# A prologue reordered: products of ones on TensorE, a first q stack of one batch, the up table loaded later

## The chip, the cores and the metric

One core of one Trainium2 chip. The metric is the device time of one execution in microseconds (us); the figure for a kernel is the median of its runs.

## The reference

A layer of cross attention and a feed-forward block, both with a residual and a layernorm ahead; 8 batches of 112 tokens of width 256, a context of 375 tokens of width 192, 16 heads of 16.

```python
def attention(query, key_value):          # query = layernorm(x)
    q = (query @ Wq + bq).reshape(B, Nq, H, D).transpose(0, 2, 1, 3)
    k, v = ...                            # the same from key_value with Wk, bk and Wv, bv
    attn = jnp.einsum('bhqd,bhkd->bhqk', q, k) * scale
    attn = softmax(clip(attn, -CLAMP, CLAMP))
    return jnp.einsum('bhqk,bhkd->bqhd', attn, v).reshape(B, Nq, Cq) @ Wo + bo

def ffn(x):                               # x = layernorm(x)
    h = x @ W_exp + b_exp                 # 256 -> 1024
    h = butterfly(h, up_weights)          # 10 stages, each mixes pairs of the 1024
    h = gelu(h + up_bias)
    h = butterfly(h, down_weights)
    return h @ W_con + b_con + down_bias

x = x + attention(layernorm(x), ctx)
x = x + ffn(layernorm(x))
```

## The kernel before

**Weights.** The butterflies act on the weights, not on the tokens: a table of factors is folded into W_exp (for up) and W_con (for down), and the tokens then see two dense products. The seven low stages of a butterfly are products of table rows, built by GpSimd in six multiplications of doubling size (`low_stages`, line 1322, the operation on line 1341); TensorE multiplies the result into the weights (`low_up`, 8 products), ScalarE copies each out (`keep_up`), and the three high stages are element products on GpSimd over 1024 columns (`high_stage`, lines 1357 to 1366).

**q and k in three bf16 parts.** Queries and keys are cut into three bf16 parts each (high, middle, low) and stacked on 96 partitions, so that one bf16 product gives the score of a head to about float32. For each group of q and each half of k: TensorE projects (`project_q`, L385; `project_k`, L309), ScalarE takes the high part (`q_high`, L696; `k_high`, L668), VectorE the rest (`q_rest`, L989; `k_rest_of`, L901, L907), ScalarE the middle part (`q_mid`, L703; `k_mid`, L674), VectorE or GpSimd the low part (`q_low`, L996, L1319; `k_low`, L913, L1313). Transfers from SBUF to SBUF then lay the parts into the stacks: `stack_k` on SyncE (L231) and `stack_q` (L195), six for each batch of keys and six for each stack of queries, 3 of the high part, 2 of the middle, 1 of the low. The q groups n = 0 to 5 are three token groups (batches 0 and 1, 2 to 4, 5 to 7) times two halves of the channels; the stacks are these three.

**Batches.** For each batch, 8 pairs of heads are scored for their row maxima (`score_pair`, L332, read by `pair_max` on VectorE, L921), the maxima are transposed (`transpose_maxima`, L338) and written by ScalarE as another row of the stacks (`row_of_maxima`, L709), and the scores are computed once more, transposed, with the maximum taken off by a selector row (`selectors` on GpSimd, L1371). Then exp, and the product with v. The step of batch b runs the pairs of batch b + 1 and the projections of batch b + 2 between its own work. The low part of the keys of batch b + 2 is cut by GpSimd between two products of a high stage: two `k_low` in each of the six calls of `high_stage`.

**Order.** Every engine's order is written out by hand, and semaphores join them. The prologue of TensorE: keys of batch 0, transposes of the first tokens, the first q groups, v and keys of batch 1, then the 8 pairs of batch 0 (`score_pair(0, p)`) with q groups 2 to 5, v of batch 1 and `low_up` between them, then the maxima of batch 0. The ones that the change touches:

```python
# TensorE, lines 443 to 452
            project_v(1, (2,), JB)
            score_pair(0, 6)
            pe.wait_ge(S["wexp_in"], 16)
            pe.wait_ge(S["low_up"], LOW - 1)
            pe.wait_ge(S["qr_done"], 5)
            low_up(0)
            pe.wait_ge(S["qr_done"], 6)
            low_up(1)
            score_pair(0, 7)
            low_up(2)
```

GpSimd's prologue (lines 1381 to 1405) is: rstd of the first layernorm; a wait for all normalised tiles (`ln_done`); a wait for the table (`up_in`); `low_stages`; `k_low` and `q_low` of groups 2 and 3; `selectors`; `q_low` of groups 4 and 5; then a wait for `u_done`, all eight `keep_up`; then `high_stage`, six times. ScalarE issues the loads of the weights before its first operation, the table last (L663).

Of the kernel before, what the change touches and what calls it, by code (L numbers as in the profile page):

```python
# [7 lines left out]
BF16 = mybir.dt.bfloat16  # L8
# [34 lines left out]
Q_STACKS = Q_TOKENS  # L43
# [4 lines left out]
def program(nc, x, ctx, wq, bq, wk, wv, wo, bo, wexp, fu, fd, cu, cd, upb, wcon, bcon, dbias,  # L48
            ident, ones_row, identb, out):
    es = ExitStack()  # L50
    with es:
# [19 lines left out]
        def sem(name):  # L71
# [75 lines left out]
        ltot, isnan, ones = sb("ltot", [P, 1]), sb("isnan", [P, 1]), sb("ones", [P, 1])  # L147
        gelu_of_one = sb("gelu_of_one", [1, 1])
# [3 lines left out]
            x_in0 x_in1 ctx_in0 ctx_in1 ctx_in2 wq_in wk_in wv_in ident_in identb_in up_in wexp_in cu_in down_in wcon_in misc_in  # L152
            dve_set sel_done sel_in ln_stats ln_rstd ln_done xt_ready xt_done xt_turned q_ready qh_done qr_done qm_done ql_done
            q_in0 q_in1 q_in2 mean_col kst_in0 kst_in1 kst_in2
# [9 lines left out]
        q_in = [S["q_in0"], S["q_in1"], S["q_in2"]]  # L164
# [10 lines left out]
        def parts_of_q(part, n):  # L175

            first, many = Q_STACKS[n]
            return q_place[part][:, 2 * NQ * first:2 * NQ * (first + many)].rearrange("p (m t) -> p m t", m=2)
# [7 lines left out]
        def rest_of_q(n):  # L186

            mg, k = n % 2, Q_TOKENS[n // 2][1]
            return (psum[:, RINGB[mg], :] if n < 2 else q32[:, mg, :])[:, 0:k * NQ]
# [32 lines left out]
        def _(sp):  # L222
# [31 lines left out]
            stack_k(1, 1)  # L254
            sp.wait_ge(S["kl_done"], 4)
# [3 lines left out]
            for part in range(3):  # L259
                stack_q(sp, 1, part)  # L260
# [6 lines left out]
            for b in range(NB - 2):  # L267
# [11 lines left out]
                if b == 1:  # L279
                    sp.wait_ge(S["ql_done"], 6)  # L280
                    for part in range(3):
                        stack_q(sp, 2, part)
# [19 lines left out]
        def _(pe):  # L302
# [123 lines left out]
            pe.wait_ge(S["ql_done"], 1)  # L426
            project_q(2)
            pe.wait_ge(S["v_done"], 2)
            score_pair(0, 1)
            pe.wait_ge(S["ql_done"], 2)  # L430
            project_q(3)
            score_pair(0, 2)
            pe.wait_ge(S["k_done"], 3)
            project_v(1, (0, 1), OB)
            score_pair(0, 3)
            pe.wait_ge(S["qr_done"], 3)
            project_q(4)
            score_pair(0, 4)
            pe.wait_ge(S["qr_done"], 4)
            project_q(5)  # L440
            score_pair(0, 5)
            pe.wait_ge(S["k_done"], 4)
            project_v(1, (2,), JB)
            score_pair(0, 6)
# [3 lines left out]
            low_up(0)  # L448
            pe.wait_ge(S["qr_done"], 6)
# [55 lines left out]
            def step(b):  # L505
# [12 lines left out]
                for n in (1, 2):  # L518
                    if b + 1 == Q_STACKS[n][0]:
                        pe.wait_ge(q_in[n], 16 * SLOTS)  # L520
# [132 lines left out]
        def _(act):  # L653
# [5 lines left out]
            act.dma_start(bq_sb[:, :], bq).then_inc(S["wq_in"], 16)  # L659
# [3 lines left out]
            act.dma_start(table[:, 0:TW], fu).then_inc(S["up_in"], 16)  # L663
# [28 lines left out]
            def q_high(n):  # L692
# [3 lines left out]
                af(parts_of_q(0, n // 2)[:, mg, :], psum[:, RINGB[mg], 0:k * NQ], ACT.Identity,  # L696
                   bias=bq_sb[:, mg:mg + 1]).then_inc(S["qh_done"], 1)

            def q_mid(n):
# [3 lines left out]
                af(parts_of_q(1, n // 2)[:, mg, :], rest_of_q(n), ACT.Copy).then_inc(S["qm_done"], 1)  # L703
# [157 lines left out]
        def _(dve):  # L861

            dve.memset(psum[:, OB, :], 1.0).then_inc(S["o_taken"], 1)
# [121 lines left out]
            def q_rest(n):  # L985
# [3 lines left out]
                dve.scalar_tensor_tensor(out=rest_of_q(n), in0=psum[:, RINGB[mg], 0:k * NQ], scalar=bq_sb[:, mg:mg + 1],  # L989
                                         in1=parts_of_q(0, n // 2)[:, mg, :],  # L990
                                         op0=ALU.add, op1=ALU.subtract).then_inc(S["qr_done"], 1)

            def q_low(n):

                dve.wait_ge(S["qm_done"], n + 1)
                dve.tensor_tensor(parts_of_q(2, n // 2)[:, n % 2, :], rest_of_q(n), parts_of_q(1, n // 2)[:, n % 2, :],  # L996
# [58 lines left out]
            k_rest_of(2, OB)  # L1055
            pair_max(0)
            k_rest_of(3, JB)
            pair_max(1)
            q_rest(2)
            pair_max(2)  # L1060
            q_rest(3)
            pair_max(3)
            pair_max(4)
            dve.wait_ge(S["ql_done"], 3)
            q_rest(4)
            pair_max(5)
            dve.wait_ge(S["ql_done"], 4)
            q_rest(5)
            pair_max(6)
# [220 lines left out]
        def _(pool):  # L1290
# [25 lines left out]
            def q_low(n):  # L1316

                pool.wait_ge(S["qm_done"], n + 1)
                tt(parts_of_q(2, n // 2)[:, n % 2, :], rest_of_q(n), parts_of_q(1, n // 2)[:, n % 2, :],  # L1319
# [65 lines left out]
            pool.wait_ge(S["up_in"], 16)  # L1385
            low_stages(False, "low_up")
# [161 lines left out]
```

## Time and profile before

| | |
|---|---|
| median of 3 runs | 198.28 us (196.84, 198.28, 199.68) |
| profiled execution | 199.34 us, its span 197.5 us |
| mean granted TensorE clock | 0.991 |
| busy share of the span | PE 92%, VectorE (DVE) 70%, GpSimd (POOL) 66%, ScalarE (ACT) 62% |
| transfers | 22.72 MB in 14176 packets |

The span runs from the first to the last instruction; the time of an execution is a little longer than its span. PE is TensorE, PEld its weight loads, SP is SyncE; a "q" behind an engine's name (ACTq, SPq) is its queue, where transfers are issued. L309 is line 309 of the kernel. Instructions that follow one another and are alike are merged into one row with their count.

### The profile page before, as it was taken

The page shows a single profiled execution, that of the slowest core. Times are in us where ns is not written, and L with a number is a line of the kernel's source. Part 1 is how long each engine was busy: PE and PEld are TensorE (multiplying, and loading weights), DVE is VectorE, ACT ScalarE, POOL GpSimd, SP SyncE. Part 2 cuts the span into 40 slices and gives each one's busy share as a digit, 9 for nine tenths or more (in the row PEclk, how much of TensorE's full clock was granted, in tenths as well). Part 3 has the DMA queues.
Part 4 walks back from the last instruction along what each step waited for, and adds up shares of the span by engine and source line. Part 5 has one row for each costly group of instructions (what it writes and reads, how often), then busy time and mean ns, then how long its engine had stood idle before and what let it go on. Part 6 is the DMA issues. An engine that isn't in the chain of part 4 may idle for free.

```text
span 197.5 us, 4743 instructions
## 1 busy us (share of the span) xinstructions
PE 181.8 (92%) x1842; PEld 139.7 (71%) x1842; DVE 137.3 (70%) x310; ACT 121.5 (62%) x243; POOL 129.7 (66%) x106
## 2 busy tenths in 40 slices
PE   0799599889999999999999999998998999999994
PEld 0476376557768668677677676876586997899994
DVE  6668268577488789689788886998959987551110
ACT  0355244765876875875958858889695689970000
POOL 0104949659999999999999999899702540065000
PEclk9999789999999999999999999999999999999999
DMA  6969988887708929719238065000000000001011
GB/s 179 296 216 251 323 203 227 131 226 217 163 2 206 240 73 252 254 44 219 73 96 186 20 161 136 5 0 5 5 0 0 3 0 0 0 0 56 27 53 53
DMA packets 14176, 22.72 MB, mean 115 GB/s; under 512 B 2274, under 2 KB 12132, under 8 KB 13860
## 3 DMA queue, kind: packets, MB, share of 16 engines
q1 hardware_dynamic: 12768, 20.23, 40.5%
q10 hardware_dynamic: 1380, 2.14, 3.7%
q8 instruction: 14, 0.23, 0.5%
q14 instruction: 14, 0.11, 0.2%
HBM read 8.87 MB, written 0.92 MB: 50 GB/s over the span
## 4 chain that ended last, share of the span: by engine, by line
POOL 50%; PE 30%; DVE 7%; DMA 5%; issue 4%; SPq 3%; ACT 1%; POOLq 0%; DVEq 0%; ACTq 0%
PE psum L633 10%; PE psum L617 8%; POOL xn L1357 6%; POOL xnT L1358 6%; POOL tmp L1360 6%; POOL k_part L1313 5%; POOL wcon_sb L1366 4%; POOL u_sb L1364 4%; POOL wcon_sb L1364 4%; POOL u_sb L1366 3%; PE psum L385 3%; POOL u_sb L1363 3%; POOL wcon_sb L1363 3%; PE psum L309 3%; DMA ctx_sb<-in_ctx 2%
## 5 line engine op out<-in xcount | busy, mean ns | idle before, releaser
L921 DVE TENSOR_REDUCE negmax<-psum 112x2 f32<-112x750 f32 x64 | 58.0, 931 | 17.8 <-PE psum L332 15.8
L767 ACT ACTIVATE probs<-psum 128x448 f32<-128x448 f32 (+1 forms) x90 | 45.3, 545 | 10.9 <-PE psum L351 10.0
L332 PE MATMUL psum<-kst,qst 96*112 96x375 bf16 x128 | 31.4, 328 | 3.1 <-DMA qst<-q_all 2.3
L309 PE MATMUL psum<-ctx_sb,wk_sb 96*128 96x375 f32 (+1 forms) x64 | 26.6, 529 | 6.2 <-DMA ctx_sb<-in_ctx 6.2
L351 PEld LDWEIGHTS psum<-qst,kst 112*128 112x128 bf16 x384 | 22.8, 97 | 13.0 <-ACT probs L767 4.8
L351 PE MATMUL psum<-qst,kst 112*128 112x112 bf16 x384 | 30.4, 213 | 0.9 <-ACT probs L767 0.6
L367 PE MATMUL psum<-probs,v_sb 128*17 128x113 f32 (+1 forms) x768 | 25.6, 262 | 0.4 <-ACT probs L769 0.2
L321 PE MATMUL psum<-wv_sb,ctx_sb 96*128 96x256 f32 (+3 forms) x96 | 23.3, 380 | 0.1
L617 PE MATMUL psum<-x1T,wup 128*128 128x384 f32 (+1 forms) x96 | 21.3, 373 | 0.5 <-DVE x1T L1241 0.5
L332 PEld LDWEIGHTS psum<-kst,qst 96*112 96x112 bf16 x128 | 13.7, 131 | 10.6 <-DMA qst<-q_all 2.9
L633 PE MATMUL psum<-wdn,hid_up 128*128 128x256 f32 x112 | 19.8, 280 | 0.0
L321 PEld LDWEIGHTS psum<-wv_sb,ctx_sb 96*128 96x128 f32 (+3 forms) x96 | 17.5, 187 | 2.8 <-DVE k_rest L901 0.5
L617 PEld LDWEIGHTS psum<-x1T,wup 128*128 128x128 f32 x96 | 17.1, 188 | 3.4 <-DVE x1T L1241 0.7
L367 PEld LDWEIGHTS psum<-probs,v_sb 128*17 128x17 f32 (+1 forms) x768 | 16.4, 97 | 4.0 <-ACT probs L769 1.1
L309 PEld LDWEIGHTS psum<-ctx_sb,wk_sb 96*128 96x128 f32 (+1 forms) x64 | 12.2, 208 | 10.0 <-issue 7.3
L633 PEld LDWEIGHTS psum<-wdn,hid_up 128*128 128x128 f32 x112 | 17.2, 187 | 0.1
L633 PE MATMUL psum<-wdn,hid_low 128*128 128x256 f32 x56 | 15.6, 279 | 0.0
L1462 POOL TENSOR_TENSOR x_sb<-x,bcon_sb 128x256 f32<-128x256 f32 x7 | 5.9, 873 | 14.2 <-DVE hid_low L1250 14.2
L1250 DVE TENSOR_TENSOR hid_low<-whole,hid_up 128x384 fp32r<-128x384 f32 (+1 forms) x16 | 11.2, 709 | 5.6 <-ACT hid_up L854 5.4
L709 ACT ACTIVATE qst<-psum 16x896 bf16<-16x896 bf16 x16 | 13.9, 903 | 0.5 <-PE psum L338 0.3
L1285 DVE TENSOR_TENSOR x_sb<-psum,x_sb 128x256 f32<-128x256 f32 x7 | 3.0, 425 | 14.7 <-PE psum L633 14.7
L668 ACT ACTIVATE k_part<-psum 128x375 bf16<-128x375 f32 x14 | 6.8, 485 | 9.9 <-PE psum L309 9.9
(126 smaller groups left out, 327.6 us busy)
## 6 DMA issues: line engine op xcount, KB each, us to landing
kst<-k_part SPq DMA_DIRECT2D x42, 192.0 KB, 3.8
ctx_sb<-in_ctx SPq DMA_DIRECT2D x8, 281.2 KB, 4.7
qst<-q_all SPq DMA_DIRECT2D x12, 168.0 KB, 3.8
kst<-probs SPq DMA_DIRECT2D x6, 192.0 KB, 4.4
wexp_sb<-in_wexp SPq DMA_DIRECT2D x1, 1028.0 KB, 6.5
wcon_sb<-in_wcon SPq DMA_DIRECT2D x1, 1024.0 KB, 7.2
table<-in_fu ACTq DMA_DIRECT2D x1, 1016.0 KB, 8.9
table<-in_fd SPq DMA_DIRECT2D x1, 1016.0 KB, 7.3
```

The costliest lines, as they stand in the source:

```text
L309: last = mm(psum[:, bank, 0:NKV], wk_sb[0:k, kc, mg, :], ctx_sb[b % 3][0:k, kc, :], start=(kc == 0), stop=(kc == 1))
L321: last = mm(psum[0:m, bank, n * C:(n + 1) * C], ctx_sb[b % 3][0:k, kc, first:first + m], wv_sb[0:k, kc, :], start=(kc == 0), stop=(kc == 1))
L332: last = mm(psum[0:NQ, MAXB[p % 2] + m, 0:NKV], queries(b)[0:SROW, h, :], kst[0:SROW, b % 3, h, 0:NKV], start=True, stop=True)
L351: last = mm(block_of_scores(b, s)[:, j, :], kst[0:KROWS, b % 3, h, P * c:P * c + P], queries(b)[0:KROWS, h, :], start=True, stop=True)
L367: last = mm(psum[32 * j:32 * j + VW, bank, col:col + QW], v_sb[b % 3][0:n, c, GH * g + j, :], probs[0:n, s % 6, j, :], start=(c == 0), sto ...
L617: last = mm(psum[:, hidden_bank(task), 0:n * P], wup[a][:, kc, j * P:(j + 1) * P], x1T[b][:, kc, t0 * P:(t0 + n) * P], start=(m == 0 and k ...
L633: last = mm(psum[:, out_bank(t), 0:C], hid[a][half][:, j, (t - t0) * P:(t - t0 + 1) * P], wdn[b][:, j, :], start=(j == 0 and m == 0), stop ...
L709: af(queries(b)[SROW:KROWS, 8 * half:8 * half + 8, :], maxima_t(b, SROW, H).unsqueeze(1).to_broadcast([H, 8, NQ]), ACT.Copy).then_inc(S["r ...
L767: af(probs[0:m, s % 6, :, 0:NQ], block_of_scores(b, s)[0:m], ACT.Exp).then_inc(S["exp_done"], 1)
L921: dve.tensor_reduce(negmax[:, 2 * p:2 * p + 2, 0], psum[0:NQ, bank:bank + 2, 0:NKV], AX.X, ALU.max, negate=True).then_inc(S["s_done"], 1)
L1364: done(tt(x0, t[0], t[1], ALU.add))
L1366: done(tt(x1_, x1_, t[2], ALU.add))
```

## The change

Five things are done. (1) TensorE multiplies a tile of ones by itself twelve times before its first wait for data; the products go to a bank that nothing reads before it is written again. (2) q's first stack, of batches 0 and 1, becomes two of one batch each; the parts of the first q group are laid out by batch for it. The second of them is stacked by SyncE between two parts of the keys of batch 1. (3) TensorE transposes the first tokens inside the second key projection, and q groups 2 and 3 are projected ahead of the first pair; `score_pair(0, 6)` goes behind `low_up(0)`. (4) ScalarE and VectorE take k and q operations of the prologue in another order; the high parts of q's first stack and, behind them, the up table are issued on ScalarE's queue ahead of `q_mid(0)`. (5) GpSimd does the selectors first after `ln_done`, then `k_low` and `q_low` of groups 2 and 3, and `low_stages` behind these.

```diff
-Q_STACKS = Q_TOKENS
+Q_STACKS = [(0, 1), (1, 1), (2, 3), (5, 3)]
...
+        ones_b = sb("ones_b", [P, P], BF16)
...
         def stack_q(queue, n, part):
+            first, many = Q_STACKS[n]
+            source = q_place[part][:, 2 * NQ * first:2 * NQ * (first + many)].rearrange("p (m t) -> p m t", m=2)
             for s in range(SLOTS):
                 if Q_PART[s] == part:
-                    queue.dma_start(q_stacks[n][s:SROW:SLOTS, :, :],
-                                    parts_of_q(part, n)[:, :, :]).then_inc(q_in[n], 16)
+                    queue.dma_start(q_stacks[n][s:SROW:SLOTS, :, :], source[:, :, :]).then_inc(q_in[n], 16)
...
             sp.wait_ge(S["km_done"], 4)
             stack_k(1, 1)
+            for part in range(3):
+                stack_q(sp, 1, part)
             sp.wait_ge(S["kl_done"], 4)
             stack_k(1, 2)
...
+            def keep_busy(n):
+                for _ in range(n):
+                    mm(psum[:, 1, :].rearrange("p (a r) -> p a r", a=4), ones_b[:, :],
+                       ones_b[:, :].unsqueeze(1).to_broadcast([P, 4, P]), start=True, stop=True)
+            pe.wait_ge(S["warm"], 1)
+            keep_busy(12)
             pe.wait_ge(S["dve_set"], 1)
             pe.wait_ge(S["wk_in"], 32)
             pe.wait_ge(ctx_in[0], 16)
+            def first_x():
+                pe.wait_ge(S["ident_in"], 16)
+                transpose_x(0)
             project_k(0, 0, JB)
-            pe.wait_ge(S["ident_in"], 16)
-            transpose_x(0)
-            project_k(0, 1, 3)
-            pe.wait_ge(S["wq_in"], 32)
+            project_k(0, 1, 3, between=first_x)
+            pe.wait_ge(S["wq_in"], 16)
             pe.wait_ge(S["xt_done"], 1)
             project_q(0)
...
+            pe.wait_ge(S["xt_turned"], 1)
+            pe.wait_ge(S["xt_done"], 2)
+            pe.wait_ge(S["ql_done"], 1)
+            project_q(2)
+            pe.wait_ge(S["ql_done"], 2)
+            project_q(3)
             pe.wait_ge(S["q_in0"], 16 * SLOTS)
             pe.wait_ge(kst_in[0], 16 * SLOTS)
-            pe.wait_ge(S["xt_turned"], 1)
             pe.wait_ge(S["xt_done"], 3)
             score_pair(0, 0)
...
             pe.wait_ge(S["k_done"], 4)
             project_v(1, (2,), JB)
-            score_pair(0, 6)
+            score_pair(0, 5)
             pe.wait_ge(S["wexp_in"], 16)
             pe.wait_ge(S["low_up"], LOW - 1)
             pe.wait_ge(S["qr_done"], 5)
             low_up(0)
+            score_pair(0, 6)
             pe.wait_ge(S["qr_done"], 6)
             low_up(1)
             score_pair(0, 7)
...
-            act.dma_start(table[:, 0:TW], fu).then_inc(S["up_in"], 16)
...
             k_high(0, JB)
             copy_x(0)
+            k_high(1, 3)
             k_mid(0, JB)
-            k_high(1, 3)
+            act.wait_ge(S["bq_in"], 16)
+            q_high(0)
             k_mid(1, 3)
-            act.wait_ge(S["wq_in"], 32)
-            q_high(0)
             q_high(1)
+            act.wait_ge(S["qh_done"], 2)
+            stack_q(act, 0, 0)
+            act.dma_start(table[:, 0:TW], fu).then_inc(S["up_in"], 16)
             q_mid(0)
             q_mid(1)
-            act.wait_ge(S["qh_done"], 2)
-            stack_q(act, 0, 0)
...
             first_stats(1, (4,))
+            k_rest_in_bank(1, 3)
             k_low(0, JB)
-            k_rest_in_bank(1, 3)
-            first_stats(1, (5,))
+            first_stats(1, (5, 6))
             k_low(1, 3)
             q_rest(0)
-            first_stats(1, (6,))
             q_rest(1)
...
             pool.wait_ge(S["ln_done"], TILES)
-            pool.wait_ge(S["up_in"], 16)
-            low_stages(False, "low_up")
+            pool.wait_ge(S["identb_in"], 16)
+            selectors(0)
+            pool.wait_ge(S["sel_done"], 1)
+            selectors(1)
+            pool.wait_ge(S["sel_done"], 2)
             k_low(2)
             k_low(3)
             pool.wait_ge(S["kl_done"], 4)
             q_low(2)
             q_low(3)
             pool.wait_ge(S["ql_done"], 4)
-            pool.wait_ge(S["identb_in"], 16)
-            selectors(0)
-            pool.wait_ge(S["sel_done"], 1)
-            selectors(1)
-            pool.wait_ge(S["sel_done"], 2)
+            pool.wait_ge(S["up_in"], 16)
+            low_stages(False, "low_up")
             q_low(4)
             q_low(5)
```

VectorE's order between the q groups and the pairs of batch 0 follows the new order of TensorE: `q_rest(2)` stands before `pair_max(0)`, `q_rest(3)` behind it, `q_rest(4)` behind `pair_max(3)` and `q_rest(5)` behind `pair_max(4)`.

## Rows read from the trace of the kernel before

**Rows 1.** The chain that ended last, its share of the span by engine.

```profile
POOL 50%; PE 30%; DVE 7%; DMA 5%; issue 4%; SPq 3%; ACT 1%; POOLq 0%; DVEq 0%; ACTq 0%
```

**Rows 2.** Busy time by stretch (PE, PEld, DVE, ACT, POOL), granted clock, DMA, GB/s.

```profile
22.00:23.00 1.00, 0.20 (x1) 0.20 (x2) 0.00 (x0) 0.00 (x0) 0.92 (x2) 0.64 0.83 321
...
25.00:26.00 1.00, 1.00 (x4) 0.48 (x3) 0.11 (x1) 0.09 (x1) 0.42 (x1) 0.66 1.13 243
```

**Rows 3.** Timeline of TensorE: start, us, operation, [idle before, what ended it].

```profile
6.18 2.84 PE L309 MATMUL psum<-ctx_sb,wk_sb 96*128 96x375 f32 x4 [6.18 <-DMA ctx_sb<-in_ctx]
...
16.22 1.43 PE L309 MATMUL psum<-ctx_sb,wk_sb 96*128 96x375 f32 x4
...
22.80 0.88 PE L332 MATMUL psum<-kst,qst 96*112 96x375 bf16 x2 [2.29 <-DMA qst<-q_all]
23.47 2.40 PE L385 MATMUL psum<-xnT,wq_sb 128*128 128x336 f32 x4
...
26.03 1.29 PE L385 MATMUL psum<-xnT,wq_sb 128*128 128x336 f32 x4
...
33.62 1.35 PE L393 MATMUL psum<-wexp_sb,low_a 128*128 128x257 f32 x4
34.81 0.48 PE L332 MATMUL psum<-kst,qst 96*112 96x375 bf16 x2
```

**Rows 4.** Timeline of GpSimd, prologue, and one row of the down table's products.

```profile
18.83 0.25 POOL L1341 TENSOR_TENSOR low_b<-table 128x32 f32<-128x32 f32 x1 [1.82 <-DVE xn L885]
...
22.22 2.34 POOL L1341 TENSOR_TENSOR low_a<-low_b,table 128x1024 f32<-128x1024 f32 x1
24.52 0.90 POOL L1313 TENSOR_TENSOR probs<-k_rest,probs 128x375 bf16<-128x375 f32 x1
...
30.67 5.55 POOL L1371 COPY kst<-identb_sb 16x3072 bf16<-16x3072 bf16 x2
36.30 1.60 POOL L1319 TENSOR_TENSOR q_all<-q,q_all 128x336 bf16<-128x336 f32 x2
41.58 1.91 POOL L1357 TENSOR_TENSOR xn<-u_sb,cu_sb 128x1028 f32<-128x1028 f32 x1 [3.69 <-issue]
...
128.80 2.15 POOL L1341 TENSOR_TENSOR low_a<-low_b,table 128x1024 f32<-128x1024 f32 x1
```

**Rows 5.** Timelines of ScalarE, its queue, and VectorE, prologue.

```profile
4.41 0.59 ACTq L663 DMA_DIRECT2D table<-in_fu  x1
...
12.31 0.48 ACT L668 ACTIVATE k_part<-psum 128x375 bf16<-128x375 f32 x1 [1.43 <-PE psum L309]
...
13.79 0.78 ACT L696 ACTIVATE q_all<-psum,bq_sb 128x224 bf16<-128x224 f32 x2
14.88 0.36 ACT L703 ACTIVATE q_all<-psum 128x224 bf16<-128x224 f32 x1 [0.31 <-DVE psum L989]
15.77 2.01 ACTq L195 DMA_DIRECT2D qst<-q_all  x3
...
15.64 0.91 DVE L996 TENSOR_TENSOR q_all<-psum,q_all 128x224 bf16<-128x224 f32 x2
17.04 1.71 DVE L885 TENSOR_SCALAR xn<-x_sb,agg,rstd 128x256 f32<-128x256 f32 x5 [0.49 <-POOL rstd L1307]
...
35.33 0.94 DVE L921 TENSOR_REDUCE negmax<-psum 112x2 f32<-112x750 f32 x1 [0.27 <-PE psum L332]
```

**Rows 6.** Transfers up to 60 us: count, KB each, us from issue to landing.

```profile
table<-in_fu ACTq DMA_DIRECT2D x1, 1016.0 KB, 8.9
...
ident_sb<-in_ident ACTq DMA_DIRECT2D x1, 64.0 KB, 6.9
```

**Rows 7.** Later batches: `k_low` on GpSimd, first pairs on TensorE.

```profile
117.79 0.85 POOL L1313 TENSOR_TENSOR k_part<-k_rest,k_part 128x375 bf16<-128x375 f32 x1
...
122.34 0.48 PE L332 MATMUL psum<-kst,qst 96*112 96x375 bf16 x2
...
81.40 0.53 PE L332 MATMUL psum<-kst,qst 96*112 96x375 bf16 x2 [0.28 <-DMA kst<-k_part]
```

More of the change, by code:

```diff
@@ L151, in program @@
         S = {n: sem(n) for n in """
-            x_in0 x_in1 ctx_in0 ctx_in1 ctx_in2 wq_in wk_in wv_in ident_in identb_in up_in wexp_in cu_in down_in wcon_in misc_in
-            dve_set sel_done sel_in ln_stats ln_rstd ln_done xt_ready xt_done xt_turned q_ready qh_done qr_done qm_done ql_done
-            q_in0 q_in1 q_in2 mean_col kst_in0 kst_in1 kst_in2
+            x_in0 x_in1 ctx_in0 ctx_in1 ctx_in2 wq_in bq_in wk_in wv_in ident_in identb_in up_in wexp_in cu_in down_in wcon_in misc_in
+            warm dve_set sel_done sel_in ln_stats ln_rstd ln_done xt_ready xt_done xt_turned q_ready qh_done qr_done qm_done ql_done
+            q_in0 q_in1 q_in2 q_in3 mean_col kst_in0 kst_in1 kst_in2
             low_up low_dn u_ready u_done up_high down_high pool_step
@@ L163, in program @@
         ctx_in = [S["ctx_in0"], S["ctx_in1"], S["ctx_in2"]]
-        q_in = [S["q_in0"], S["q_in1"], S["q_in2"]]
+        q_in = [S["q_in0"], S["q_in1"], S["q_in2"], S["q_in3"]]
         kst_in = [S["kst_in0"], S["kst_in1"], S["kst_in2"]]
@@ L173, in parts_of_k, with parts_of_q, by_batch @@
             return k_part1 if b == 1 else k_part
-        def parts_of_q(part, n):
-            first, many = Q_STACKS[n]
-            return q_place[part][:, 2 * NQ * first:2 * NQ * (first + many)].rearrange("p (m t) -> p m t", m=2)
+        def parts_of_q(part, n, mg):
+            first, many = Q_TOKENS[n]
+            of_group = q_place[part][:, 2 * NQ * first:2 * NQ * (first + many)]
+            if n == 0:
+                return of_group.rearrange("p (b m t) -> p m b t", b=2, m=2)[:, mg, :, :]
+            return of_group.rearrange("p (m t) -> p m t", m=2)[:, mg, :]
+        def by_batch(n, tokens):
+            return tokens.rearrange("p (b t) -> p b t", b=2) if n == 0 else tokens
         def queries(b):
@@ L259, in _ @@
             for part in range(3):
-                stack_q(sp, 1, part)
+                stack_q(sp, 2, part)
             sp.wait_ge(S["sel_done"], 2)
@@ L281, in _ @@
                     for part in range(3):
-                        stack_q(sp, 2, part)
+                        stack_q(sp, 3, part)
                 if b == 2:
@@ L517, in step @@
                 pe.wait_ge(kst_in[(b + 1) % 3], SLOTS * landed(b + 1))
-                for n in (1, 2):
+                for n in (1, 2, 3):
                     if b + 1 == Q_STACKS[n][0]:
@@ L658, in _ @@
             act.dma_start(wq_sb[:, :, :, :], wq).then_inc(S["wq_in"], 16)
-            act.dma_start(bq_sb[:, :], bq).then_inc(S["wq_in"], 16)
+            act.dma_start(bq_sb[:, :], bq).then_inc(S["bq_in"], 16)
             act.dma_start(wv_sb[0:KC, :, :], wv[0:KC]).then_inc(S["wv_in"], 16)
@@ L702, in q_mid @@
                 act.wait_ge(S["qr_done"], n + 1)
-                af(parts_of_q(1, n // 2)[:, mg, :], rest_of_q(n), ACT.Copy).then_inc(S["qm_done"], 1)
+                af(parts_of_q(1, n // 2, mg), rest_of_q(n), ACT.Copy).then_inc(S["qm_done"], 1)
             def row_of_maxima(b, half):
@@ L861, in _ @@
         def _(dve):
+            dve.memset(ones_b[:, :], 1.0).then_inc(S["warm"], 1)
             dve.memset(psum[:, OB, :], 1.0).then_inc(S["o_taken"], 1)
@@ L988, in q_rest @@
                 dve.wait_ge(S["qh_done"], n + 1)
-                dve.scalar_tensor_tensor(out=rest_of_q(n), in0=psum[:, RINGB[mg], 0:k * NQ], scalar=bq_sb[:, mg:mg + 1],
-                                         in1=parts_of_q(0, n // 2)[:, mg, :],
+                dve.scalar_tensor_tensor(out=rest_of_q(n), in0=by_batch(n // 2, psum[:, RINGB[mg], 0:k * NQ]),
+                                         scalar=bq_sb[:, mg:mg + 1], in1=parts_of_q(0, n // 2, mg),
                                          op0=ALU.add, op1=ALU.subtract).then_inc(S["qr_done"], 1)
@@ L1055, in _ @@
             k_rest_of(2, OB)
+            k_rest_of(3, JB)
+            q_rest(2)
             pair_max(0)
-            k_rest_of(3, JB)
+            q_rest(3)
             pair_max(1)
-            q_rest(2)
             pair_max(2)
-            q_rest(3)
             pair_max(3)
-            pair_max(4)
             dve.wait_ge(S["ql_done"], 3)
             q_rest(4)
-            pair_max(5)
+            pair_max(4)
             dve.wait_ge(S["ql_done"], 4)
             q_rest(5)
+            pair_max(5)
             pair_max(6)
```

19 lines of the change are left out of this document (7 added, 12 removed).

## The prediction

> **What bounds the kernel now.** I read the chain that ended last first, then the timeline engine by engine up to 42 us, then the start of each later batch. The reader should see in [rows 1] that half of the chain is GpSimd. It enters the chain at 41.58 us, where `high_stage` starts after 3.69 us of idleness [rows 4], and its butterfly products run without a break from there to 125 us. GpSimd's `k_low` operations lie between these products, and the keys that they finish are wanted by TensorE at the start of the next batch. In the batch step that starts at 122.34 the pair of scores begins 3.7 us after `k_low` ended at 117.79 + 0.85 = 118.64, about what the stack of keys takes to land; at 81.40 TensorE even waited 0.28 us for that transfer [rows 7]. So from 41.58 on two tracks run side by side, TensorE with the batches and GpSimd with the products. A gain on one alone is lost at the next batch; only what moves both moves the end.
>
> Both start from the same place. `high_stage` needs the eighth `u_done`; the last four `low_up` products stand on TensorE behind the transposed maxima of batch 0, and those behind the last `pair_max` of batch 0, which began at 35.33 and took 0.94 [rows 5]. From its end at 36.27 to 41.58 are 5.3 us of round maxima, transpose, two rows of maxima on ScalarE and four `keep_up`. The diff leaves this tail as it is. **The question is one number: when does the last pair of batch 0 leave TensorE.** Everything behind it shifts with it, one for one.
>
> **The change, part by part.**
>
> *Products of ones.* Twelve products are issued from about 1.1 us, where TensorE is idle until 6.18. Before, the first four key products took 2.84 us and the same four took 1.43 us at 16.22 [rows 3]. By their durations the first ones ran at 1.2 GHz and the later ones at 2.4 GHz, though the clock rows show 1.00 there; they do show a fall later, to 0.64 and 0.66 as means of the seconds from 22 and from 25 [rows 2]. Twelve products of 512 columns in bf16, one column a cycle, are at the lower level 12 x 0.43 = 5.2 us, so they end by about 6.3. An overrun past 6.18 costs 0.1 us. The gain is up to 1.4 us on the first key group and 1.2 on the second. The first one is half lost: the transposes of x, now inside the second key group, want the identity, which lands at 1.74 + 6.9 = 8.64 us [rows 6]. From there: transposes to 9.4, two products to 10.05. If the clock has not risen, 0.7 us later.
>
> *Order on ScalarE.* Five operations follow: three of 0.48 us and the pair of `q_high` in 0.78, together 2.2, to 12.25. Now comes a move that costs. `stack_q(act, 0, 0)` goes ahead of `q_mid`, and the table load, issued at 4.41 before, goes behind it. ScalarE stands still while it issues: three took 2.01 us and the table 0.59 [rows 5]. So `q_mid(0)` starts at 12.25 + 2.6 + 0.05 = 14.9 (before 14.88); the 2 us gained by the clock are spent on issuing. Two `q_mid` to 15.6, the second `q_low` on VectorE to 16.2, then five norms of together 1.71: `ln_done` at 17.9. Before, the norms started at 17.04, behind rstd, and ended at 18.75. The gain is 0.85 us. Moving the last statistics forward takes rstd out of the way and costs nothing.
>
> *GpSimd.* Before, `low_stages` began at 18.83 and gave way to `k_low` at 24.52; the rest followed with waits between. Now `ln_done` is followed by selectors (5.55), two `k_low` (at most 0.90 each), two `q_low` (1.60) and `low_stages` (5.7) [rows 4]: 17.9 + 5.55 + 1.8 + 1.6 + 5.7 with 0.2 of gaps is **L = 32.75 us**, when the low products are ready. Before they were ready at 24.6 and nobody waited for them. The two `q_low` of the last group come behind and are off the path.
>
> *TensorE to its new wait.* Its work up to the second key group of batch 1 ends at about 19.5 (the 0.9 us from the norms). The two q groups, now ahead of the first pair at the higher level, take 1.29 each, with overlap 2.3: the first pair starts at 21.8 (before 22.80). Before, 10.8 us lay between the first pair and `low_up(0)` at 33.62. Out of them go the q groups (2.40 and 1.29, less overlap 3.3) and the seventh pair, 0.35 [rows 3]: 7.1 remain, so TensorE stands at the wait for `low_up` at 28.9. It idles until L, **3.9 us**. Behind that wait stand the last two pairs, which before were not behind it (the seventh) or found it done. That is the price of loading the table late.
>
> *After the wait.* The clock: TensorE idled 2.29 us before 22.80 and then ran at the lower level until about 25.7; four q products took 2.40 instead of 1.29 and a pair 0.88 instead of 0.48 [rows 2, 3]. With 3.9 us of idleness I take the lower level for 2.9 us after L. `low_up(0)`, pair, `low_up(1)`, pair are 0.9 + 0.65 + 0.9 + 0.65 + 0.25 = 3.35 us there, and 1.75 at the higher level. Then 0.94 for the last maximum and 5.3 of tail: `high_stage` starts at 32.75 + 9.6 = 42.35, against 41.58. That is **+0.8**; at the higher level it is -0.8.
>
> *The remainder.* Stacks of q: SyncE gets six more issues at about 0.67 us, 4 us, ahead of the last part of batch 1's keys. These are issued by about 28, land by 32, and are wanted only behind the last maximum at 36.27, so 4 us of cover stay; without it each microsecond counts in full. q's first stack has half the bytes. I bound its effect from 0 to 1 us earlier; none of it counts, since the wait for L hides it.
>
> Sum: -0.85 (norms) and the rest of the cleared path end in the 3.9 us wait; the end is +0.8. The profiled execution took 199.34 with a span of 197.5, 1.8 around it; changed it would show a span of 198.3 and 200.1. The median is 1.06 below the profiled one: 198.28 + 0.8 = **199.1**.
>
> A rule to weigh. The last low product took 2.34 us at 22.22, while VectorE did little, and its twin for the down table 2.15 at 128.80, beside a busy VectorE [rows 4]: no slowing, and I add nothing for moving it beside `pair_max`. The Trainium skill (GPSIMD Engine Reference, Specifications) says that GpSimd shares its SBUF interfaces with VectorE and contends with instructions that have two SBUF inputs. By it the two `q_rest` beside the products, near 0.45 us each as `q_low` is [rows 5], could hold GpSimd up for 0.9 us; the time would be 200.0, which the milder form of rival C takes in.
>
> **Rivals.**
>
> *A, the clock stays up or L comes early.* TensorE resumes at the higher level, or rstd's path gives another half microsecond. At -0.8 to -1.3: 197.2. For it: in row 22.80 the fall came only in the second before the resumption. Against: this wait is longer.
>
> *B, the wait isn't there.* If GpSimd had the low products by 28.9, VectorE's maxima would set the pace: the sixth ends at 30.2, two more and the tail put `high_stage` at 37.4, -4.2 us: 194.1. Against it stand the durations in [rows 4], which leave no gap to close; they would have to shrink by 3.9 of 14.9 us.
>
> *C, the table lands late (slower).* It took 8.9 us from issue to landing [rows 6]. Now it is issued at 14.3 and shares the engines with keys, q, the load of `wexp`, of about its own size, and batch 1's keys. With 8.9 us it lands at 23.2, before GpSimd wants it at 27.0. From 27.0 on every microsecond of landing adds one to L; over 2% slower needs a landing after 30.2, 15.9 us from issue. With 13 us it would be 199.4, with 16 us 202.4. A milder form, selectors or products slower than their rows, gives 200 to 201.5.
>
> *D, it does not do what it says:* the ones leave the clock down when the keys come. Then the second group ends 0.7 later, L too: 199.8.
>
> **How the numbers follow.** Forecast (wait at `low_up`, lower level, 198.3 to 200.0) 0.48; A 0.24; B 0.08, of which 0.05 over 2% faster; C 0.12, of which 0.04 over 2% slower; D 0.08. A measurement of this kernel tells about 2%, 4 us, from no change; the three runs shown span 2.8 us. Faster by over 2%: 0.05; within 2%: 0.90; slower: 0.05. The range takes in A and the milder part of C, 196.4 to 201.2; B and the heavy end of C stay out.
>
> **What would show it.** In the new profile: the first four key products in about 1.5 us; ScalarE's four issues from 12.3 to 14.9, with `q_mid` behind; five norms ending near 17.9; selectors on GpSimd from there, low products done at 32.7; TensorE's longest idleness in the first 40 us ahead of `low_up(0)`, some 3.9 us, released by GpSimd, with a granted clock of 0.5 behind it; `high_stage` starting at 42.3. I am wrong if that idleness is under 2 us (B), if GpSimd waits for the table (C), if the clock rows show 1.00 through the wait (A), or if the end does not follow the start of `high_stage`.

## The result and the profile after

| | before | after |
|---|---|---|
| median of 20 runs | 197.98 us (196.11 to 201.90) | 200.05 us (197.97 to 200.89) |
| ratio after to before, 95% | | 1.0136 [1.0109, 1.0162] |
| profiled execution, its span | 199.34, 197.5 us | 199.75, 197.9 us |
| mean granted clock of it | 0.991 | 0.991 |

The changed kernel is slower by 1.4% by the ratio and by 2.07 us, 1.0%, by the medians, where +0.8 us was forecast. (The ratio leaves out executions of before more than 1.5% above its fastest while the medians hold all, so a ratio here and below can be above 1 where the median is the lower one.) The 200.05 us lie inside the predicted range of 196.4 to 201.2, and 0.05 above the band of 198.3 to 200.0 that the forecast itself gave. Yet the two profiled executions differ by only 0.4 us. That gap between the two comparisons is the subject of what follows.

The chain of after by engine, which answers to [rows 1]:

```profile
PE 52%; POOL 18%; DVE 8%; issue 8%; DMA 6%; ACT 4%; ACTq 2%; POOLq 0%; DVEq 0%
```

In this execution the chain leaves GpSimd for TensorE at 77.64, in the third `high_stage`, through a transfer of keys. The two tracks were close in [rows 7] too; which of them the chain names is no measure of what limits. TensorE up to the last products of the prologue, in start, us, operation and the idleness before it; it answers to [rows 3]:

```profile
1.04 4.96 PE L410 MATMUL psum<-ones_b 128*128 128x512 bf16 x12 [1.04 <-DVE ones_b L885]
6.03 2.13 PE L320 MATMUL psum<-ctx_sb,wk_sb 96*128 96x375 f32 x6
8.34 0.66 PE L388 MATMUL psum<-ident_sb,xn 128*128 128x128 f32 x4 [0.17 <-DMA ident_sb<-in_ident]
...
19.64 2.42 PE L396 MATMUL psum<-xnT,wq_sb 128*128 128x336 f32 x8
21.90 0.80 PE L343 MATMUL psum<-kst,qst 96*112 96x375 bf16 x4
...
28.36 0.48 PE L343 MATMUL psum<-kst,qst 96*112 96x375 bf16 x2
33.03 1.20 PE L404 MATMUL psum<-wexp_sb,low_a 128*128 128x257 f32 x2 [4.19 <-issue]
34.02 0.83 PE L343 MATMUL psum<-kst,qst 96*112 96x375 bf16 x2
34.65 1.06 PE L404 MATMUL psum<-wexp_sb,low_a 128*128 128x257 f32 x2
35.51 0.83 PE L343 MATMUL psum<-kst,qst 96*112 96x375 bf16 x2
```

The first four key products take 1.50 us where they took 2.84 before (the row of 6.03 holds six), the wait for the first q stack is gone (21.90 has no bracket), and in its place TensorE stands 4.19 us before `low_up(0)`. "issue" names no releaser there; GpSimd does. Its timeline, which answers to [rows 4]:

```profile
18.11 5.55 POOL L1393 COPY kst<-identb_sb 16x3072 bf16<-16x3072 bf16 x2 [4.23 <-DVE xn L908]
...
30.59 2.34 POOL L1363 TENSOR_TENSOR low_a<-low_b,table 128x1024 f32<-128x1024 f32 x1
32.89 1.60 POOL L1341 TENSOR_TENSOR q_all<-q,q_all 128x336 bf16<-128x336 f32 x2
42.62 1.91 POOL L1379 TENSOR_TENSOR xn<-u_sb,cu_sb 128x1028 f32<-128x1028 f32 x1 [8.13 <-issue]
```

The last low product ends at 30.59 + 2.34 = 32.93, and 0.1 us later TensorE goes on. `high_stage` starts 1.04 us later than in [rows 4]. The granted clock, which answers to [rows 2] (behind the stretch and its width stand the busy times of PE, PEld, DVE, ACT and POOL, and then, as the sixth figure, the clock):

```profile
31.00:32.00 1.00, 0.00 (x0) 0.00 (x0) 0.00 (x0) 0.00 (x0) 1.00 (x1) 1.00 1.01 301
32.00:33.00 1.00, 0.00 (x0) 0.00 (x0) 0.00 (x0) 0.00 (x0) 1.00 (x2) 0.91 1.05 237
33.00:34.00 1.00, 0.97 (x2) 0.71 (x3) 0.00 (x0) 0.00 (x0) 1.00 (x2) 0.50 1.10 251
...
35.00:36.00 1.00, 1.00 (x4) 0.61 (x3) 0.83 (x1) 0.25 (x1) 0.00 (x0) 0.50 1.97 319
36.00:37.00 1.00, 1.00 (x6) 0.76 (x4) 0.62 (x1) 0.32 (x2) 0.00 (x0) 0.88 0.93 87
```

It falls to 1.2 GHz late in the wait (0.91 as the mean of the second from 32) and the low products run on it. Before, it fell late in the wait ahead of the first pair: 0.64 as the mean of the second from 22, with the pair at 22.80. ScalarE and VectorE, which answer to [rows 5]:

```profile
12.46 1.98 ACTq L205 DMA_DIRECT2D qst<-q_all  x3
14.48 0.83 ACTq L743 DMA_DIRECT2D table<-in_fu  x1
15.35 0.60 ACT L724 ACTIVATE q_all<-psum 128x224 bf16<-128x224 f32 x2 [2.92 <-issue]
```

```profile
15.74 0.69 DVE L1019 TENSOR_TENSOR q_all<-psum,q_all 128x224 bf16<-128x224 f32 x2 [2.33 <-ACT q_all L724]
16.35 1.70 DVE L908 TENSOR_SCALAR xn<-x_sb,agg,rstd 128x256 f32<-128x256 f32 x5
```

The table in the list of transfers, which answers to [rows 6]: 14.48 + 6.4 = 20.9, long before GpSimd wants it at 27.20.

```profile
table<-in_fu ACTq DMA_DIRECT2D x1, 1016.0 KB, 6.4
```

From 42.62 on the batches are those of before, shifted: `transpose_maxima` opens each of the eight steps, the first at 36.96 before and 38.00 after, the last at 132.20 and 133.37. The last contraction, of `hid_up` with `wdn` ahead of the output, starts at 174.98 and 176.14, so 1.16 us of the shift are still there. Only in it does before lose 0.75 us, in the rows by line:

```profile
L633 PE MATMUL psum<-wdn,hid_up 128*128 128x256 f32 x112 | 19.8, 280 | 0.0
```

```profile
L655 PE MATMUL psum<-wdn,hid_up 128*128 128x256 f32 x112 | 19.1, 276 | 0.0
```

### The profile page after: what moved, and what is told of

Same layout as the page of the kernel before. It is cut to its first block, busy times and chain, and to the rows that moved or that the text cites. A ratio compares the mean times of both kernels' runs of the same rounds, so it can differ in the third digit from the quotient of the medians.

```text
span 197.9 us, 4774 instructions
## 1 busy us (share of the span) xinstructions
PE 183.4 (93%) x1854; PEld 139.4 (70%) x1854; DVE 136.8 (69%) x311; ACT 121.8 (62%) x243; POOL 129.7 (66%) x106
## 4 chain that ended last, share of the span: by engine, by line
PE 52%; POOL 18%; DVE 8%; issue 8%; DMA 6%; ACT 4%; ACTq 2%; POOLq 0%; DVEq 0%
PE psum L655 10%; PE psum L639 8%; PE psum L378 6%; PE psum L362 6%; PE psum L343 5%; PE psum L332 5%; PE psum L320 5%; DMA wq_sb<-in_wq 4%; POOL xn L1379 3%; POOL xnT L1380 3%; POOL tmp L1382 3%; PE psum L396 3%; POOL k_part L1335 3%; DMA kst<-k_part 2%; POOL u_sb L1386 2%
## 5 line engine op out<-in xcount | busy, mean ns | idle before, releaser
L320 PE MATMUL psum<-ctx_sb,wk_sb 96*128 96x375 f32 (+1 forms) x64 | 24.1, 485 | 0.0
L655 PE MATMUL psum<-wdn,hid_up 128*128 128x256 f32 x112 | 19.1, 276 | 0.0
L320 PEld LDWEIGHTS psum<-ctx_sb,wk_sb 96*128 96x128 f32 (+1 forms) x64 | 11.2, 190 | 3.7 <-issue 0.6
```

Of the source, the lines that this page charges most:

```text
L320: last = mm(psum[:, bank, 0:NKV], wk_sb[0:k, kc, mg, :], ctx_sb[b % 3][0:k, kc, :], start=(kc == 0), stop=(kc == 1))
L655: last = mm(psum[:, out_bank(t), 0:C], hid[a][half][:, j, (t - t0) * P:(t - t0 + 1) * P], wdn[b][:, j, :], start=(j == 0 and m == 0), stop ...
```

## The experiments

The theory in the end: the wait of 2.3 us before and that of 4.2 us after differ in how often the clock falls in them, so that the median of before belongs to a mixture of two kinds of execution. (The first experiments, written down earlier, only held that the loss sits in the wait for the low products.) Rival: something behind the prologue (keys, transfers) costs the extra microsecond. "Before" was run beside every group of kernels, with medians of 198.68, 197.59 and 197.79; every ratio below is to its own. Below, "clock 1.00" means a mean granted clock of at least 0.998 over an execution, "lower" 0.981 to 0.991. The experiments on the kernel before that use ones also add their tile, its memset on VectorE and a semaphore.

**The ones alone.** The kernel before and

```diff
+            pe.wait_ge(S["warm"], 1)
+            keep_busy(12)
             pe.wait_ge(S["dve_set"], 1)
```

> The kernel before with the twelve products of ones alone. Theory 1 (the loss sits in the wait for the low products): this part is harmless or good; the first keys come 1.4 us sooner, but the first pair still waits for q's transfers, which were bound by the volume of transfers; so 0 to -1 us against before, 197 to 198. Rival (the ones themselves cost, through a clock state or the later layout of memory): +1 us or more over before.

Measured: 199.86 us over 6 runs, ratio 1.0162 [1.0101, 1.0223], lower in all six. Missed, on the other side: 197 to 198 was expected, and the number is the rival's, +1 us or more. The keys took 1.50 us for four, as wished, but the pair waits for a transfer:

```profile
16.97 1.43 PE L310 MATMUL psum<-ctx_sb,wk_sb 96*128 96x375 f32 x4
22.50 0.88 PE L333 MATMUL psum<-kst,qst 96*112 96x375 bf16 x2 [4.10 <-DMA qst<-q_all]
23.17 2.45 PE L386 MATMUL psum<-xnT,wq_sb 128*128 128x336 f32 x4
```

The work gained is spent waiting: 4.10 us instead of the 2.29 of [rows 3]. The first pair starts only 0.3 us earlier, and in this profile the clock is down from 22 until into the second from 28 (0.67). `high_stage` starts at 42.89.

**The ones, and ones in the wait.**

```diff
+            pe.wait_ge(S["warm"], 1)
+            keep_busy(12)
...
+            pe.wait_ge(S["xt_done"], 3)
+            keep_busy(15, 0)
             pe.wait_ge(S["q_in0"], 16 * SLOTS)
```

> The kernel before with twelve products of ones at the start and fifteen more in the wait ahead of the first pair, which the ones at the start lengthened from 2.3 to 4.1 us. Theory 2: what made the ones at the start cost 1.2 us was the fall of the clock in the longer wait; with that filled the time is 196.3 to 196.8, 3.3 below the kernel with the first ones alone. Rival (products of ones cost by themselves): 199 or more.

Measured: 196.92 us over 12 runs, ratio 0.9993 [0.9961, 1.0024], clock 1.00 in all twelve, `high_stage` at 39.26. 0.1 us above the expected 196.3 to 196.8, and 2.9 us by the medians below the ones alone, from products that compute nothing.

```profile
18.10 3.40 PE L400 MATMUL psum<-ones_b 128*128 128x512 bf16 x15
21.82 0.53 PE L333 MATMUL psum<-kst,qst 96*112 96x375 bf16 x2 [0.32 <-DMA qst<-q_all]
22.18 1.30 PE L386 MATMUL psum<-xnT,wq_sb 128*128 128x336 f32 x4
```

**Ones in the wait alone.** The same with no ones at the start and nine in the wait.

```diff
+            pe.wait_ge(S["xt_done"], 3)
+            keep_busy(9, 0)
             pe.wait_ge(S["q_in0"], 16 * SLOTS)
```

> The kernel before with nine products of ones in TensorE's wait ahead of the first pair (about 1.9 us of work in a wait of 2.3), none at the start. Eighteen executions of the kernel before lay between 196.0 and 200.0 us, those with a mean granted clock of 0.999 to 1.000 at 196.0 to 197.8 and those with 0.983 to 0.991 at 198.6 to 200.0. Theory 2 (the wait ahead of the first pair brings the clock down in about half of the executions, and the profiled one was of these): every execution now has a clock of 0.99 or better by the record's count of 1.000, the time is 196.0 to 197.8, median 196.8. Rival (the spread has another cause): the executions still reach 199 and more.

Measured: 198.19 us over 12 runs, ratio 1.0027 [0.9985, 1.0069]; clock 1.00 in all twelve and the times within 2.0 us of each other. Half a hit: the clock holds, but the median does not come down to the expected 196.8, and three executions reach 199.06 to 199.40, as the rival had it. In the profile the first pair waits for the q stack until 23.44, where before it started at 22.80:

```profile
23.44 0.53 PE L333 MATMUL psum<-kst,qst 96*112 96x375 bf16 x2 [1.80 <-DMA qst<-q_all]
```

The six transfers of q took 4.5 to 6.0 us there, and 3.9 to 5.0 in the first profile of before. Why isn't settled. So ones in this wait keep the clock, which is shown, but alone they gained nothing.

**Before once more**, unchanged, to see an execution of the other kind.

> The kernel before once more, unchanged, for a second profile of it. Theory 2 (its executions fall into two groups by whether the clock falls in the wait ahead of the first pair): ratio 1.00; if this profile has a mean clock of 1.000, the pair behind that wait takes 0.5 us and the q group 1.3 instead of 2.4, high_stage starts near 40.0 instead of 41.58 and the span is about 195.5; if it has 0.991, all is as in the first profile, 197.5. Rival: a clock of 1.000 with a span of 197 or more.

Measured: 199.08 us over 10 runs, ratio 1.0043 [0.9972, 1.0113], and the profile caught an execution at 0.998:

```profile
22.11 0.53 PE L332 MATMUL psum<-kst,qst 96*112 96x375 bf16 x2 [2.24 <-DMA qst<-q_all]
22.47 1.29 PE L385 MATMUL psum<-xnT,wq_sb 128*128 128x336 f32 x4
```

```profile
22.00:23.00 1.00, 0.89 (x4) 0.72 (x5) 0.33 (x1) 0.00 (x0) 1.00 (x1) 1.00 1.07 444
23.00:24.00 1.00, 1.00 (x6) 0.68 (x5) 1.00 (x2) 0.20 (x1) 1.00 (x2) 1.00 0.87 342
```

```profile
39.47 1.91 POOL L1357 TENSOR_TENSOR xn<-u_sb,cu_sb 128x1028 f32<-128x1028 f32 x1 [3.69 <-issue]
```

The same wait, 2.24 us against the 2.29 of [rows 3], and no fall in it; `high_stage` starts 2.11 us earlier than in [rows 4]. Of these 2.11, 0.69 lie ahead of the wait's end (22.11 against 22.80), 0.48 of that in the second key group, which took 2.13 us instead of 2.61; the other 1.42 are the lower clock behind the wait. The executions of before in these sessions and those of after, by their mean clock (for the 20 of before in the first table no clocks are on record):

| | clock 1.00 | lower |
|---|---|---|
| before, 76 executions | 40, median 197.05 (195.99 to 198.66) | 36, median 199.45 (198.05 to 202.72) |
| after, 20 executions | 1, 197.97 | 19, median 200.05 (199.40 to 200.89) |

This is the missing microsecond. A rule of the Trainium skill fits (TensorE: Matmul & The Clock Gate, What's actually happening): the windows in which the chip judges activity run freely and do not start anew with a kernel, so the moment of a change differs from one execution to the next. The 40 and 36 executions of one kernel agree with it; no run here separates it from another cause that differs by execution.

**After, with the wait filled.**

```diff
             pe.wait_ge(S["wexp_in"], 16)
-            pe.wait_ge(S["low_up"], LOW - 1)
             pe.wait_ge(S["qr_done"], 5)
+            keep_busy(18, 4)
+            pe.wait_ge(S["low_up"], LOW - 1)
```

> The changed kernel with 18 more products of ones in TensorE's wait for the low products, 3.9 us of work in a wait of 4.2. Theory 1: the wait stays, the clock does not fall behind it; high_stage starts at about 41.0 instead of 42.6, the time is 1.6 us or more below the changed kernel, 198.3, and the runs lie closer together. Rival (the clock after the wait is not what costs): unchanged at 200.0, or longer if the products overrun the wait.

Measured: 198.30 us over 7 runs, ratio 1.0073 [1.0034, 1.0113], clock 1.00 in all. As expected. L stays where it was, and the work behind it takes half:

```profile
28.65 4.05 PE L410 MATMUL psum<-ones_b 128*128 128x512 bf16 x18
32.98 0.70 PE L404 MATMUL psum<-wexp_sb,low_a 128*128 128x257 f32 x2 [0.28 <-POOL low_a L1364]
33.51 0.48 PE L343 MATMUL psum<-kst,qst 96*112 96x375 bf16 x2
```

`high_stage` starts at 41.13, 8.21 us behind L where after has 9.69: 1.5 us of lower clock. Against before at the same clock (39.47, 197.05 us) it is still later by 1.66, in time by 1.25 us. So at either level the changed prologue is the later one; the clock is only part of it, the wait for GpSimd the other.

**Pairs ahead of the wait.** `score_pair(0, 6)` and `score_pair(0, 7)` go ahead of the wait for `low_up`.

```diff
             score_pair(0, 5)
+            score_pair(0, 6)
+            score_pair(0, 7)
             pe.wait_ge(S["wexp_in"], 16)
...
             low_up(0)
-            score_pair(0, 6)
...
             low_up(1)
-            score_pair(0, 7)
```

> The changed kernel with the last two pairs of batch 0 ahead of the wait for the low products, nothing else changed. Theory 1 (what costs is that these pairs stand behind the wait): the maxima are done at about 32.2, the eight low_up follow the wait at 32.9, high_stage starts near 40, 2.5 us earlier than in the changed kernel: 197.5. Rival (the low products themselves set the end, whoever stands behind them): at most 1 us, 199 to 200.

Measured: 198.26 us over 6 runs, ratio 1.0118 [1.0046, 1.019], lower in all; 0.8 above the expectation and below the rival's 199 to 200. `high_stage` starts at 40.84, 1.8 us earlier than in after, where 2.5 were expected. The maxima are off the wait, but `low_up` still stands behind it, idle 2.33 us, and its first eight products run at 1.2 GHz:

```profile
32.60 3.65 PE L404 MATMUL psum<-wexp_sb,low_a 128*128 128x257 f32 x8 [2.33 <-issue]
```

**The table's load and its products apart.** Three kernels: the load early and the products first (as before the change); the load alone early; the products alone first. The load goes behind that of `identb_sb`; on GpSimd the low products and the selectors change places.

```diff
             act.dma_start(identb_sb[:, :], identb).then_inc(S["identb_in"], 16)
+            act.dma_start(table[:, 0:TW], fu).then_inc(S["up_in"], 16)
...
             stack_q(act, 0, 0)
-            act.dma_start(table[:, 0:TW], fu).then_inc(S["up_in"], 16)
             q_mid(0)
```

```diff
             pool.wait_ge(S["ln_done"], TILES)
+            pool.wait_ge(S["up_in"], 16)
+            low_stages(False, "low_up")
...
+            pool.wait_ge(S["identb_in"], 16)
+            selectors(0)
...
             q_low(4)
```

Both:

> The changed kernel with the table loaded where it was before and the low products back at the head of GpSimd's work, selectors behind. Theory 1: the low products are done at 23.9, TensorE does not wait at low_up, the last maximum ends at 32, and high_stage starts at 37.3 to 38.3 (the keys of batch 1 land at 33.7 and may hold 0.9 of it): 195.7, below both kernels. Rival (the loss of the change is elsewhere: small packets, more transfers, the order on ScalarE): stays above before, 198 to 200.

Load alone:

> The changed kernel with the table's load back at its early place, its products still last on GpSimd. Theory 1 (it is the products' place that makes the wait, not the load's; GpSimd never waited for the table): the wait at low_up stays within 1 us of 4.2; ScalarE is free 0.83 us sooner, so the low products are done at 32.1 and the time is 0.8 below the changed kernel: 199.2. Rival (the late load is the cost): 196 to 197.

Products alone:

> The changed kernel with the low products back at the head of GpSimd's work, the table's load still behind q's high parts. It landed at 20.9 us there. Theory 1 (the place of the products is what costs): GpSimd waits for the table until 20.9, the products are done at 26.6, before TensorE asks at 28.8; k_low and q_low come 3 us later and hold q_rest(4) for about 2; high_stage starts near 39, the time is 196.5 to 197.5. Rival (the late load costs as much as the late products): 199 or more.

| median us (ratio to before) | products last | products first |
|---|---|---|
| load late | 200.05 (1.0136), after | 200.43 (1.0144 [1.0084, 1.0204]) |
| load early | 199.15 (1.0093 [1.0059, 1.0126]) | 196.08 (0.9943 [0.9897, 0.9989]) |

The corner of both came out at 0.4 above its expectation, the load alone on it, the products alone 3 us above, where its rival had put it (199 or more). There GpSimd stands before the table, whose landing now counts:

```profile
20.88 0.24 POOL L1363 TENSOR_TENSOR low_b<-table 128x32 f32<-128x32 f32 x1 [7.17 <-DMA table<-in_fu]
```

`high_stage` starts at 39.86, earlier than in after, but the keys of batches 1 and 2 come late with everything that stands behind the products on GpSimd (TensorE waits 2.3 us for them in all), and the clock was lower in all ten. Neither half of the restored order is worth a microsecond alone; both together are worth 4.0 by the medians. Here too two kinds are mixed: with both, seven of twelve executions were at clock 1.00 (median 195.77) and five lower (196.91 to 200.36, median 199.15). Against after at the lower level that is 0.9 us, and the rest comes from executions that keep the clock. With both, TensorE does not wait for `low_up` at all and `high_stage` starts at 36.63, 6.0 earlier than in after. Two of these 6.0 are given back here:

```profile
50.32 0.53 PE L343 MATMUL psum<-kst,qst 96*112 96x375 bf16 x2 [1.82 <-DMA kst<-k_part]
```

**A load out of the way of the keys.** At 33.82 SyncE issues the 1 MB load of `wcon`, which takes 8.1 us to land, and from 40.51 the keys that are late at 50.32; their six transfers take 5.1 us in the median. In the kernel with both restored it goes behind the last stack of batch 2's keys:

```diff
-            sp.dma_start(wcon_sb[:, :, :], wcon).then_inc(S["wcon_in"], 16)
-            sp.dma_start(cd_sb[:, :, :, :, :], cd).then_inc(S["wcon_in"], 16)
...
                 stack_k(b + 2, 2)
+                if b == 0:
+                    sp.dma_start(wcon_sb[:, :, :], wcon).then_inc(S["wcon_in"], 16)
+                    sp.dma_start(cd_sb[:, :, :, :, :], cd).then_inc(S["wcon_in"], 16)
```

> The kernel with the early table and early products, and the load of the down weights (1 MB) moved behind the keys of batch 2. There high_stage started 6.0 us before the changed kernel's but the span was only 3.7 shorter; TensorE waited 1.8 us for the keys of batch 2, which shared the transfer engines with that load. Theory 3 (the missing 2 us are that wait): the wait goes, the time is 194.3, 1.8 below 196.1. Rival (another bound took over, GpSimd's pace): 195.5 to 196.1.

Measured: **193.74 us** over 6 runs, ratio 0.9819 [0.9755, 0.9882], clock 1.00 in all. This beats both kernels, by 4 and by 6 us. It is 0.6 below the expected 194.3 and excludes the rival's 195.5 to 196.1; against the executions with both restored that kept the clock (195.77) the gain is 2.0 us. The keys' transfers take 3.5 us. The trace shows only part of the gain at its place: TensorE's waits for keys fall from 2.1 us in all to 1.0. Of the 2.5 us between the two spans another 0.8 lie ahead of `high_stage`, in work done before the load was issued, and 0.7 in the last contraction (see Open). Its row of the waits of TensorE for keys (total, times, longest), and the start of `high_stage`:

```profile
PE psum L344 <- DMA kst<-k_part: 1.0, 2, 0.6
```

```profile
35.83 1.91 POOL L1380 TENSOR_TENSOR xn<-u_sb,cu_sb 128x1028 f32<-128x1028 f32 x1 [2.60 <-issue]
```

**What the other parts are worth there.** Two parts of the change taken out of this best kernel. The ones:

```diff
-            keep_busy(12)
```

> The fast version (early table, early products, down weights behind the keys of batch 2) without the twelve products of ones. The first keys run at the lower level again, 1.4 us longer, of which the wait for the identity hides 0.7: 0.7 to 1.5 us above 193.7, so 194.4 to 195.2. Rival (the ones are worth nothing once the wait for q is covered): 193.7.

Measured: 195.24 us over 4 runs, ratio 0.9883 [0.9758, 1.0008]; `high_stage` at 37.65. The ones are worth 1.5 us here by the medians and 1.8 by `high_stage`, as expected at the upper end; the intervals of four and six runs overlap. What the ones are worth in after itself, where the wait for `low_up` stands behind them, no run shows. And the split of q's first stack:

```diff
-Q_STACKS = [(0, 1), (1, 1), (2, 3), (5, 3)]
+Q_STACKS = Q_TOKENS
```

> The fast version with q's first stack of two batches again, everything else kept. If the split is worth what the bytes say, q's last part lands at about 22 instead of before 20.6, the first pair waits some 1.3 us: 195.0, with a fall of the clock unlikely in so short a wait. Rival (the two q groups ahead of the first pair cover the transfer anyway, and SyncE saves six issues): 193.5 to 193.9.

Measured: 194.81 us over 4 runs, ratio 0.9844 [0.9729, 0.9958]; `high_stage` at 36.82. As expected: the split is worth 1.1 us by the medians and 1.0 by `high_stage`, with overlapping intervals again, and with a last contraction that took 0.75 us longer in its trace (see Open), which may be part of the 1.1. Its trace shows the wait that the small stack avoids:

```profile
21.56 0.84 PE L340 MATMUL psum<-kst,qst 96*112 96x375 bf16 x4 [0.69 <-DMA qst<-q_all]
```

## Why the prediction was right or wrong

**The bound held.** The end follows the start of `high_stage`: +1.04 there, +1.16 at the last contraction. Between kernels it held to within 1 us as long as TensorE did not wait for keys; where `high_stage` came 6 us earlier, the keys of batch 2 became the next limit. The prediction had named that second track but no size for it.

**The terms held.** The keys' pace (1.50, forecast about 1.5), the transposes behind the identity (8.34, forecast 8.64), the four issues of ScalarE (12.46 to 15.3, forecast 12.3 to 14.9), the norms' end (18.05, forecast 17.9), selectors to L (14.82 us, forecast 14.85), L itself (32.93, forecast 32.75), where TensorE stands (28.84, forecast 28.9), the wait (4.19, forecast 3.9), the level behind it (0.50), `high_stage` (42.62, forecast 42.35). The table landed at 20.9 where I had 23.2, and C, its being late, did not come in. The forecast for GpSimd with contention added 0.9 us; selectors to L took nothing more than their rows. That hardly tests the Trainium skill's rule (GPSIMD Engine Reference, Specifications), which speaks of two SBUF inputs: of the tensors that the two `q_rest` read, one lies in PSUM (L1012).

**A** (the clock stays up) came in 1 execution of 20. The milder **C**, selectors or products slower than their rows, had 200 to 201.5, in which 200.05 lies, but its condition did not come. **D**, with 199.8 near the number too, is excluded by the first keys. **B** could not come by shorter rows, as said, but by another order it did: with the table early and its products first, `high_stage` starts at 36.63, where B had 37.4.

**The step that failed is the last one, "the median is 1.06 below the profiled one: 198.28 + 0.8".** The 0.8 was worked out against an execution whose clock had fallen in the 2.29 us wait, and then put on a median that mixes such executions (199.45) with those in which it did not fall (197.05), 36 to 40. The change takes this mixture away: behind its 4.2 us wait 19 of 20 are at the lower level. Against the lower part of before, after is later by 200.05 - 199.45 = 0.6 us, against the upper part by 3.0, against the median of all 76, 198.1, by 2. That 0.6 comes near the 0.8 is partly luck: the shift was larger, 1.16 at the last contraction, and 0.75 of it went in that contraction for a reason that is not known. Before the subtraction of 1.06 the forecast for after stood at 200.1, and that is where its median lies. The missing term is thus half of the 2.4 us between the two kinds, +1.2. It could be suspected beforehand: the profiled execution lay 1.06 us above the median and showed a clock of 0.991, and the range of the three runs was 2.8 us.

**What the sum does not show:** I counted the ones as a gain of 1.2 to 1.4 us on the keys, hidden by the wait for L. In the kernel before, alone, they make it 1.6% slower by the ratio, since the time gained lengthens a wait in which the clock then falls in every execution.

**Open.** The last contraction takes 22.5 us from its start to the end of the span in both profiles of before and in three variants, and 21.8 in after and the eight others, with products of 280 and 276 ns; nothing in the edits goes along with it. It makes the profiled pair look closer (+0.4) than the shift of 1.16, and it stands in every comparison of a kernel of one group with one of the other. Open is also what decides beside the length of a wait: waits of 2.2 to 2.3 us did not act alike in before and with the pairs first (see below), and in the kernel with the early table, five of twelve executions lost the clock at a place that no trace caught.

## What to carry to other kernels

Before a difference is put on a median, ask of which kind the profiled execution is: compare its mean clock and its time with the runs', and work the change out against each kind. A wait in which the clock falls in some executions costs that fall times its share; work saved ahead of a transfer lengthens the wait and can make the share whole. Products nobody reads, put in such a wait, kept the clock up in all 31 executions of three kernels, but gained time in two of them only (2.9 and 1.75 us) and nothing in the third, so measure it. And where a stage is pulled forward, look which big load now lies ahead of its small transfers.

## What the runs showed of the hardware that was not expected

- The same wait of TensorE, 2.24 and 2.29 us in two executions of one kernel, ends at 2.4 GHz in one and at 1.2 in the other; `high_stage` starts at 39.47 and 41.58. In the kernels whose profile has a wait of 4.1 to 4.2 us (after, the ones alone, the load alone early) 37 of 38 executions had the lower mean clock. But so had all six with the pairs first, whose longest wait is 2.33 us, behind one of 0.96, and all ten with the products alone first, where the profile shows the fall in the second from 32 (0.69), behind waits of 1.35 and 0.24: the length of one wait does not decide it.
- 15 products of ones in such a wait were worth 2.9 us (199.86 to 196.92), nine in the shorter one of before nothing (198.19).
- The up table of 1 MB landed in 6.4 us behind the q stacks, and in 8.9 [rows 6] with the other weights. The `wcon` load of 1 MB ahead of batch 2's keys had their transfers land in 5.1 us, behind them in 3.5; its own landing took 8.1 and 5.8 us.
